# Eight graph-network and feed-forward stages: three interleaved graphs in place of two, with new PSUM banks, engine orders and filler counts

## The diff under test

- Three graphs are in flight, in lanes `a` (g0, one PSUM bank), `e` (f0, g1, f1, g2; two banks) and `l` (f2, g3, f3; five banks). There are 18 rounds: `a` alone, `a` and `e`, 14 with all three, `e` and `l`, `l` alone.
- g0 has its own scratch, mask and transposed tile and a single copy of each; its six gate matmuls of a step go through one bank, each evacuation before the next group, where three banks held them before. The layer norm of g0, which stood ahead by a round, moves into lane `a`.
- In f0 both hidden halves use one bank (two before); g1 turns through one bank instead of two; g1's projection and its source score are one matmul of 129 columns, instead of 128 columns and a separate 128-column matmul. f1 and g2 are laid out over two banks.
- Adjacency copies of ScalarE and mask writes of VectorE are issued in four pieces.
- Every engine has a new order for each kind of round. TensorE's string has 48, 67, 21, 120 and 305 digits in the five kinds of rounds (two fillers each).

The lines below leave out loads, stores, semaphore tables, most of f1 and g2, the bank numbers of the other engines, and all but the first line of each order string.

```diff
 LANES = 2
...
-PE_FIRST = (
-    "ewwwwwwwwwwwwwwwwewwwwwwwweeeeeeeeeewwwwwwwwwwwwwwwwwwwwwwwwwwwwwwweeeeeeeeeewwwwwwwwwwwwwwwwwwwwwww"
...
-PE_LAST = (
-    "lwwwwwwwwwwwwwwwwwwwwwwwwwwwwwwwwwllllwwwwwwwwllllllwwwwwwwwwwwwwwwwwwwwwwwwwwwwwwwwwwwwwwwwwwwwwwww"
...
 PE_TURNS = (
-    "ee7777eeeeelelleleleelllllleeeeeeellll7777llllell7777777777777777777777777777777leellllllllleleeeeel"
...
+    ("ppaaaaaaaaaaaa1111111111111111aaaaaaaaaaa7777777777777777aaaaaaaaaaa7777777777777777a"),
+    ("aeaeeeeaeeaaaeaeeeeeeeeeeeeeeeeeeaeeeeeeeeeeeeaeeeeeeeeeeeeeaeeeeeaa77777777777777777aeeeeaeeeaaaaaeaeeeaeeeea"
...
+    ("llllelallllaeleleae77777777aallaalllllllallaeea7777777777777llelleleeeeeleeeleeeleeeeeellellaeeeeeaeeelllleeel"
...
+    ("lllelllllleeeell77777777777777e777777777777llel77777777777lellllellele22222222222222222222222222222lleelelllll"
...
+    ("lllllllllll777777777777777777777777777lll7777777777llllllll22222222222222222222222222222222222222222llllllll77"
...
 banks = [ctx.enter_context(nc.psum_tensor(f"ps{i}", [P, 512], F32)) for i in range(8)]
-PS, EP, LP = [banks[0:4], banks[4:8]], banks[0:3], banks[3:8]
+EP, AP, LP = banks[0:2], banks[2], banks[3:8]
...
-def halves(turns, early, late, first=None, last=None, prepare=None, keep=None, keep_bank=None):
-
-    for h in range(graphs + 1):
-        run = {"e": phase(early, h) if h < graphs else iter(()), "l": phase(late, h - 1) if h else iter(()),
-               "p": prepare() if prepare and not h else iter(())}
-        for turn in turns if 0 < h < graphs else (last if h else first) or "":
-            if turn == "w":
-                keep(h)
-            elif turn.isdigit():
+def thirds(turns, stages, prepare=None, keep_bank=None):
+
+    for h in range(graphs + 2):
+        run = {lane: phase(stages[n], h - n) if 0 <= h - n < graphs else iter(()) for n, lane in enumerate("ael")}
+        run["p"] = prepare() if prepare and not h else iter(())
+        for turn in turns[min(h, 2) if h < graphs else h - graphs + 3]:
+            if turn.isdigit():
                 keep_bank(int(turn))
             else:
                 next(run[turn], None)
-        for which in "pel":
+        for which in "pael":
             for _ in run[which]:
                 pass
...
+        def g0_columns(g):
+            yield
+            if g:
+                pe.wait_ge(*done("x_first", g - 1))
+            pe.wait_ge(*done("xa_ready", g, T - 1))
+            for t in range(T):
+                last = pe.transpose(ap(P, P, t * P), XLN[:, t, 0:D], ident)
+            last.then_inc(s["xTa_psum"], 1)
...
-            h = XT[g]
+            h = XTA[:, :]
             if k == 0:
                 yield
-                pe.wait_ge(*done("xT_ready", g, G0))
-                rows = [XLN[g][:, t, :] for t in range(T)]
+                pe.wait_ge(*done("xTa_ready", g))
+                rows = [XLN[:, t, :] for t in range(T)]
             else:
                 yield
                 pe.wait_ge(*done("h_ready", g, k - 1))
-                rows = [cut(g, G0_M, N)[:, tile(t)] for t in range(T)]
+                rows = [mid(G0_M)[:, tile(t)] for t in range(T)]
                 for t in range(T):
-                    last = pe.transpose(ep(1, P, P, t * P), h[:, tile(t)], ident)
+                    last = pe.transpose(ap(P, P, t * P), h[:, tile(t)], ident)
                 last.then_inc(s["rows_psum"], 1)
-            mm(ep(0), W("g0_whh")[:, tile(2)], h[:, :]).then_inc(s["gate_psum"], 1)
-            yield
-            mm(ep(2), W("g0_whh")[:, tile(0)], h[:, :], stop=False)
-            if k == 0:
-                yield
-                pe.wait_ge(*done("masks_ready", g))
-                if g:
-                    pe.wait_ge(*done("x_new", g - 1, 3))
-            else:
                 yield
                 pe.wait_ge(*done("rows_ready", g, k - 1))
+            mm(ap(), W("g0_whh")[:, tile(2)], h).then_inc(s["gate_psum"], 1)
+            yield
+            pe.wait_ge(*done("hn_ready", g, k))
             for t in range(T):
                 if t:
                     yield
-                last = mm(ep(1), rows[t], AF[g][:, t, :], start=t == 0, stop=t == T - 1)
+                if k == 0:
+                    pe.wait_ge(*done("masks_ready", g, t))
+                last = mm(ap(), rows[t], MASK[:, t, :], start=t == 0, stop=t == T - 1)
             last.then_inc(s["aggr_psum"], 1)
-            yield
-            pe.wait_ge(*done("hn_ready", g, k))
-            mm(ep(0), W("g0_whh")[:, tile(1)], h[:, :], stop=False)
 
         def g0_gates(g, k):
+            h, ag = XTA[:, :], mid(G0_AG)
+            wgi = M("g0_wgi")[:, tile(k, 3 * D)]
             yield
             pe.wait_ge(*done("aggr_ready", g, k))
-            ag = cut(g, G0_AG, N)
-            wgi = M("g0_wgi")[:, tile(k, 3 * D)]
-            mm(ep(2), wgi[:, tile(0)], ag, start=False).then_inc(s["gate_psum"], 1)
-            yield
-            mm(ep(1), wgi[:, tile(2)], ag).then_inc(s["gate_psum"], 1)
-            yield
-            mm(ep(0), wgi[:, tile(1)], ag, start=False).then_inc(s["gate_psum"], 1)
+            mm(ap(), W("g0_whh")[:, tile(0)], h, stop=False)
+            yield
+            mm(ap(), wgi[:, tile(0)], ag, start=False).then_inc(s["gate_psum"], 1)
+            yield
+            pe.wait_ge(*done("r_ready", g, k))
+            mm(ap(), wgi[:, tile(2)], ag).then_inc(s["gate_psum"], 1)
+            yield
+            pe.wait_ge(*done("u_ready", g, k))
+            mm(ap(), W("g0_whh")[:, tile(1)], h, stop=False)
+            yield
+            mm(ap(), wgi[:, tile(1)], ag, start=False).then_inc(s["gate_psum"], 1)
...
-        def f0_hidden(g, e):
-            for k in range(2):
-                if e:
-                    yield
-                    pe.wait_ge(*done("hid_ready", g, 2 * e - 2 + k))
-                mm(ep(k), W("f0_w1")[:, tile(2 * e + k)], XT[g][:, :]).then_inc(s["hid_psum"], 1)
-
-        def f0_out(g, e):
-            yield
-            pe.wait_ge(*done("hid_ready", g, 2 * e + 1))
-            if e == 0:
-                pe.wait_ge(*done("half_gap", g))
-            else:
-                pe.wait_ge(*done("combined", g, e - 1))
-            for t in range(T):
-                if t:
-                    yield
+        def f0_hidden(g, e, k):
+            yield
+            if e or k:
+                pe.wait_ge(*done("hid_ready", g, 2 * e + k - 1))
+            mm(ep(0), W("f0_w1")[:, tile(2 * e + k)], XT[g][:, :]).then_inc(s["hid_psum"], 1)
+
+        def f0_out(g, e, tiles):
+            for t in tiles:
+                yield
+                if t == 0:
+                    pe.wait_ge(*done("hid_ready", g, 2 * e + 1))
+                    if e == 0:
+                        pe.wait_ge(*done("half_gap", g))
+                    else:
+                        pe.wait_ge(*done("combined", g, e - 1))
                 for k in range(2):
-                    last = mm(ep(2, D, P, t * D), cut(g, F0_HID + (2 * (e % 2) + k) * N, N)[:, tile(t)],
+                    last = mm(ep(1, D, P, t * D), cut(g, F0_HID + (2 * (e % 2) + k) * N, N)[:, tile(t)],
                               W("f0_w2")[:, tile(2 * e + k)], start=k == 0, stop=k == 1)
-            last.then_inc(s["y_psum"], 1)
+            if T - 1 in tiles:
+                last.then_inc(s["y_psum"], 1)
 
...
-            pe.wait_ge(*done("xT_ready", g, G1))
+            pe.wait_ge(*done("xT_ready", g, G1 - 1))
+            for t in range(T):
+                if t == T // 2:
+                    yield
+                last = mm(ep(t // 2, D + 1, P, t % 2 * 256), XT[g][:, tile(t)], M("g1_wf")[:, 0:D + 1])
+                if t % 2:
+                    last.then_inc(s["wh_psum"], 1)
+            yield
+            pe.wait_ge(*done("wh_ready", g))
             mm(ep(0), M("g1_wa2"), XT[g][:, :]).then_inc(s["fj_psum"], 1)
-            yield
-            for t in range(T):
-                if t == T // 2:
-                    yield
-                mm(ep(1, D, P, t * D), XT[g][:, tile(t)], W("g1_w"))
-                last = mm(ep(2, P, P, t * P), XT[g][:, tile(t)], M("g1_wa1"))
-            last.then_inc(s["wh_psum"], 1)
...
+                pe.wait_ge(*done("wh_ready", g, 1))
+            else:
+                pe.wait_ge(*done("p1T_ready", g, t - 1))
             for j in range(T):
-                last = pe.transpose(ep(1 + t % 2, P, P, j * P), cut(g, G1_P + t % 2 * N, N)[:, tile(j)], ident)
+                last = pe.transpose(ep(1, P, P, j * P), cut(g, G1_P + t % 2 * N, N)[:, tile(j)], ident)
             last.then_inc(s["p1T_psum"], 1)
 
...
+                pe.wait_ge(*done("xT_ready", g, F1 - 1))
             if t >= 2:
                 yield
-                pe.wait_ge(*done("sl_shifted", g, t - 2))
-            mm(ep(t % 2), XT[g][:, tile(t)], M("f1_ws"), stop=False)
-            mm(ep(t % 2), ones_bf[:, :], bias_parts[:, :], start=False).then_inc(s["sl_psum"], 1)
+                pe.wait_ge(*done("sl_shifted", g, 0 if t == 2 else t - 1))
```

(96 more changed lines are left out.)

428 lines of the change are left out of this document (212 added, 216 removed).

## The program it belongs to

```python
x   : (16, 512, 128) float32      # 16 graphs of 512 nodes
adj : (16, 512, 512) int32        # 0/1, read by g0, g1, g2
# g0: gated graph network, 3 steps of: m = h @ weight[k]; a = adj-sum of m; h = gru_cell(a, h)
def _gru_cell(inp, h, w_ih, w_hh, b_ih, b_hh):
    gi = inp @ w_ih.T + b_ih
    gh = h @ w_hh.T + b_hh
    i_r, i_z, i_n = jnp.split(gi, 3, axis=-1)
    h_r, h_z, h_n = jnp.split(gh, 3, axis=-1)
    r = jax.nn.sigmoid(i_r + h_r)
    z = jax.nn.sigmoid(i_z + h_z)
    n = jnp.tanh(i_n + r * h_n)
    return (1.0 - z) * n + z * h
# f0: mixture of 8 experts (hidden 256, gelu)      f1: sliced attention, 8 heads, 64 slices
# g1: graph attention, one head, elu               f2: state-space block, chunks of 128
# g2: mean of the neighbours' messages             f3: feed-forward (hidden 512) on routed rows
# g3: masked attention, 4 heads, 2 layers
```

## Baseline

| | |
|---|---|
| time, median of 3 runs | 3326.07 us (3326.05 to 3329.3) |
| profiled execution, span | 3325.0 us |
| TensorE matmul busy | 3186.7 us, 96% (24992 instructions) |
| TensorE weight load busy | 2271.8 us, 68% |
| VectorE busy | 2205.0 us, 66% |
| ScalarE busy | 1787.2 us, 54% |
| GpSimd busy | 630.2 us, 19% |
| chain that ended last | TensorE 72%, VectorE 14%, ScalarE 9%, issue 3% |

### Its profile

One profiled execution on the slowest core, in us unless ns is written; L12 is line 12 of the kernel. 1 busy time (PEld: TensorE's weight loads), 2 busy tenths in 40 slices (PEclk: granted clock), 3 DMA queues, 4 the chain that ended last, 5 costly groups with the idle time before them and its releaser, 6 DMA issues.

```text
span 3325.0 us, 63136 instructions
## 1 busy us (share of the span) xinstructions
PE 3186.7 (96%) x24992; PEld 2271.8 (68%) x24992; DVE 2205.0 (66%) x6966; ACT 1787.2 (54%) x3341; POOL 630.2 (19%) x788
## 2 busy tenths in 40 slices
PE   8899999999999999999999999999999999999999
PEld 5766667666676666667666676666667666666687
DVE  3566667676676766667666676676767676676654
ACT  2346465474646647465574646546465564646534
POOL 0002212031121302212031121302112130121302
PEclk9989999999999999999999999999999999999999
DMA  3000000000000000000000000000000000000000
GB/s 136 1 6 3 17 7 1 23 1 20 5 17 7 1 23 1 17 8 5 19 2 20 4 17 7 1 23 1 20 4 17 7 1 20 1 4 4 1 8 5
DMA packets 28775, 40.72 MB, mean 12 GB/s; under 512 B 1344, under 2 KB 17728, under 8 KB 28224
## 3 DMA queue, kind: packets, MB, share of 16 engines
q1 hardware_dynamic: 28480, 36.67, 3.5%
HBM read 28.28 MB, written 4.19 MB: 10 GB/s over the span
## 4 chain that ended last, share of the span: by engine, by line
PE 72%; DVE 14%; ACT 9%; issue 3%; POOL 1%; DVEq 0%
PE ps L445 59%; ACT scratch L1074 6%; PE ps L909 6%; DVE scratch L1393 4%; DVE scratch L1387 3%; PE ps L454 2%; DVE scratch L1879 2%; DVE scratch L1896 1%; PE ps L1062 1%; POOL scratch L2105 1%; DVE scratch L1390 1%; ACT adjf L1074 1%; PE ps L617 1%; ACT xT L1074 1%; ACT L1074 1%
## 5 line engine op out<-in xcount | busy, mean ns | idle before, releaser
L1074 ACT ACTIVATE scratch<-scratch 128x512 f32<-128x512 f32 (+4 forms) x832 | 567.6, 694 | 139.1 <-DVE scratch L1879 69.1
L445 PE MATMUL ps<-xT,weights_sb 128*128 128x512 f32 x1152 | 565.8, 601 | 7.3 <-ACT xT L1074 7.2
L445 PE MATMUL ps<-scratch 128*128 128x128 f32 (+6 forms) x4608 | 529.1, 379 | 27.1 <-ACT adjf L1074 6.6
L2105 POOL TENSOR_SCALAR scratch<-scratch 128x512 f32<-128x512 f32 x512 | 347.4, 696 | 975.0 <-DVE scratch L1886 975.0
L445 PE MATMUL ps<-weights_sb,scratch 128*128 128x128 f32 (+3 forms) x3840 | 489.3, 277 | 1.4
L445 PEld LDWEIGHTS ps<-weights_sb,scratch 128*128 128x128 f32 (+3 forms) x3840 | 438.3, 182 | 51.4 <-issue 39.3
L445 PEld LDWEIGHTS ps<-scratch 128*128 128x128 f32 (+5 forms) x4608 | 340.6, 160 | 127.0 <-issue 62.6
L1074 ACT ACTIVATE scratch<-ps 128x512 f32<-128x512 f32 (+2 forms) x384 | 212.1, 561 | 330.3 <-PE ps L445 213.7
L2088 POOL TENSOR_TENSOR rstd<-ve,minus_half 128x4 f32<-128x4 f32 x126 | 128.8, 1022 | 1232.1 <-DVE ve L1390 1230.5
L1879 DVE CUSTOM_DVE_ANT_0 scratch<-ps,nomask 128x512 f32<-128x512 f32 x512 | 334.3, 684 | 41.5 <-PE ps L445 40.4
L909 PE MATMUL ps<-weights_sb,scratch 128*128 128x128 f32 x2048 | 308.3, 278 | 29.9 <-ACT adjf L1074 7.8
(11 more groups left out here) (167 smaller groups left out, 4547.8 us busy)
## 6 DMA issues: line engine op xcount, KB each, us to landing
adj<-adj SPq DMA_DIRECT2D x16, 1024.0 KB, 5.8
weights_sb<-weights SPq DMA_DIRECT2D x1, 4605.0 KB, 18.9
x_in<-x SPq DMA_DIRECT2D x16, 256.0 KB, 2.8
scratch<-scratch SPq DMA_DIRECT2D x32, 128.0 KB, 2.3
out<-x SPq DMA_DIRECT2D x16, 256.0 KB, 2.5
scratch<-raw SPq DMA_DIRECT2D x1, 1645.0 KB, 22.3
weights_sb<-weights SPq DMA_DIRECT2D x1, 499.0 KB, 6.0
scratch<-raw SPq DMA_DIRECT2D x1, 384.0 KB, 5.0
```

What stands on the lines that cost most here:

```text
L445: return pe.matmul(o, lhsT, rhs, start=start, stop=stop, **k)
L1074: return act.activation(o, a, func, **k)
L2105: pool.tensor_scalar(p, p, cut(g, G3_RI + n, 1), 1.0, ALU.mult, ALU.mult).then_inc(s["att_p"], 1)
```

## A guess before measuring

TensorE was taken to bound the kernel: 14 steady rounds of about 180 us (169.1 needed, 3.0 fillers, 8 idle) give 2520 us, the edges 523 us, together 3043 us, range 2985 to 3125.

## On the chip

The kernel now needs 4.7% less time.

The kernel after takes 3170.39 us (median of 4 runs, 3164.83 to 3173.81), the kernel before 3326.33 us: a ratio of 0.953 (95% interval 0.9515 to 0.9541), 156 us less. The forecast was 3043 us, with 2985 us as its lower and 3125 us as its upper bound.

What follows compares the result with a forecast made beforehand.

Steps and rivals of the forecast that it cites:

- the mechanism and the sign: Steady rounds: a third independent graph fills TensorE's fillers and idle time, saving about 19 us in each of 14; faster 0.93.
- 170.6 us of needed TensorE work: Steady two-lane round of the kernel before: 198.5 us holds 170.6 needed TensorE work, 20.7 fillers and 7.2 idle.
- 169.1 us of needed work: Steady round of the kernel after: needed TensorE work once the separate score matmul, 1.5 us a round, goes.
- Idle time, forecast at 8: Steady round of the kernel after: 8 us of TensorE idle time kept within about 180 us.
- TensorE bounds the kernel: Rounds with both lanes, kernel before: TensorE busy 2869.2 of 2977.0 us at full clock, VectorE 2044.5, ScalarE 1678.8.
- I had forecast 163 for it: Edge round of e with l: 169.1 less 33 us, with 240 fillers (17) and waits, about 163 us.
- 33 us for lane `a`: The g0 stage: 60 fp32 matmuls of 512 columns, two instructions of about 0.49 us each, plus transposes, some 33 us.
- The first round, 87 us against 62: Edge round with lane a alone: about 62 us, where it took 57.5 before.
- The rival named in the forecast: Steady rounds: evacuation waits with table loads cost 22 us more each, the time ends at 3360 us; slower 0.05.
- Its first half: Shared banks: g0's gates and the experts' hidden halves take turns, each waiting for an evacuation of about 0.7 us.
- Its second half: ScalarE: table loads as three lanes alternate, counted with the evacuation waits in the 22 us more per steady round.

## Review

### Why the direction was right and the size wrong

**The main cause of the gain.** A third graph in flight put its g0 into time in which the other two waited. A steady round (all lanes at work) fell from 198.8 to 186.8 us, and there are 14 in place of 15: 2615 us against 2977. The edge rounds grew from 348 to 557 us, since the pipeline has one stage more to fill and to empty. 362 less 209 is the 153 us between the two profiles. With the fillers of the steady rounds left out of both kernels the rounds take 204.7 and 186.8 us, and TensorE is idle for 22.7 and 11.5 us of them: the gain is in the waits, and not in the smaller number of fillers. What the new engine orders, the merged score matmul and the fewer table loads on ScalarE gave of it was not measured apart from the third lane. The forecast had the mechanism and the sign; it had the gain at 283 us.

**The step that failed: "170.6 us of needed TensorE work".** The forecast took the busy time of TensorE in a steady round of the kernel before, subtracted the busy time of its fillers, and took off 1.5 us for the merged score matmul: 169.1 us of needed work in a round of the kernel after. 95 us of the miss of 129 (3172 profiled against 3043) lie in the 14 steady rounds, 6.8 us each, and nearly all of it in this term: it measured 174.95 by the same subtraction (177.6 busy less 2.67 of fillers), and 175.3 in the kernel after with all steady fillers left out. Idle time, forecast at 8, was 9.2. Subtracting was the mistake, and the kernel before could have told. These are one of its rounds (length, busy time and instructions of each engine, granted clock, DMA), then its fillers and its most frequent wide matmul, of 512 columns, in that round (behind the bar: time that the group covers, mean ns of one, idle time before them):

```profile
780.90:979.80 198.90, 191.72 (x1467) 135.28 (x1466) 136.89 (x434) 111.92 (x209) 39.43 (x50) 1.00 0.04 10
L1066 PE MATMUL ps<-ident_bf 128*128 128x128 bf16 x290 | 20.7, 219 | 0.0
L445 PE MATMUL ps<-xT,weights_sb 128*128 128x512 f32 x72 | 35.4, 601 | 0.5 <-ACT xT L1074 0.5
```

One filler lasts 219 ns, yet 290 of them cover 20.7 us, 71 ns each; a wide instruction lasts 601 ns, yet in a row a new one mostly starts after 430 ns. So neighbours overlap, and a group's time includes its overlap with what stands before and behind it. By the spans of the single instructions, the matmuls that are not fillers cover 175.8 us a round and the fillers 20.7, but both together 191.6: 4.9 us are counted in both. In the round shown, 3.7 us of this are tails of other matmuls under the first filler of a group (there are 27 groups), and 1.1 us are tails of fillers under the next matmul. (The profile models where a matmul ends, so these are its figures, not a direct measurement.) The needed work was thus 175.8 us, and 174.3 without the score matmul, where the forecast had 169.1. The Trainium skill, page "TensorE: Matmul & The Clock Gate", section "Step-by-step: what each phase is for", says that an isolated matmul cannot hide its drain while a stream of them overlaps it; 601 ns for one and 430 ns in a row agree with that. A run agrees as well: with the fillers taken out of the kernel before, its busy time fell by 9.6 us a round and not by 20.7: 4.9 us are the overlap, and 6.2 us are the same matmuls taking longer at a mean clock of 0.96.

The low clock behind the 4.8 us gap at a round's head (0.50, which is 1.2 GHz, for some 6 us) adds to the needed work of the kernel after. This is one group of wide matmuls in 13 of its rounds, and in a round at full clock of the same kernel with that gap filled by fillers:

```profile
L439 PE MATMUL ps<-xT,weights_sb 128*128 128x512 f32 x702 | 382.8, 644 | 9.1 <-ACT xT L1079 8.9
...
L430 PE MATMUL ps<-xT,weights_sb 128*128 128x512 f32 x54 | 27.2, 599 | 0.7 <-ACT xT L1070 0.7
```

With 644 ns in place of 599 for one, the matmuls that are not fillers cover 175.3 us against 173.2: 2.1 us. Gap and low clock together were worth less than that in time. Filling the gap took 13.5 us off the kernel, and the six rounds of it at full clock took 185.2 us each against 186.8: a cost of 1.6 us a round, 22 us in all.

**"TensorE bounds the kernel" was only half true.** With half of one product left out, 64 of TensorE's instructions a round (5.9 us of its busy time), the round got 3.5 us shorter. And the round without lane `a` (the stage g0), where TensorE has 26 us less of needed work, still took 183.0 us, where the full one takes 186.8. I had forecast 163 for it: 136 of work, 17 of fillers, 10 of waits. It had 148.8 us of work, 15.0 of fillers and 19.2 idle. This term was 20 us short: 13 of work and 9 of idle time, less 2 of fillers. Of the 13, 6 are the subtraction and the clock as above, and 7 come from taking off 33 us for lane `a`, where the two rounds differ by 26.2 (g0 is 30 matmuls of 512 columns, 60 instructions, and not 60 matmuls as the forecast has it). The idle time stands in the handovers of the lanes `e` and `l` among each other and with the other engines, the longest 4.8 us; whether these lanes' own chains or this order of the strings set the 183 us was not tested. In the orders run, the third lane cost 3.8 us more than the round without it.

**The first round, 87 us against 62.** Its start: the preparation of fused weights stands ahead of g0, which begins at 29.9 us, where it began at 16.2: 13.7 us. Its length: a gate step with all handovers through one bank. TensorE in the second of the three steps of the kernel before, at full clock (start, us, ..., in brackets the idle time before it):

```profile
30.11 0.66 PE L470 MATMUL ps<-weights_sb,xT 128*128 128x128 f32 x4
30.60 1.88 PE L445 MATMUL ps<-xT,weights_sb 128*128 128x512 f32 x4
32.32 3.60 PE L445 MATMUL ps<-adjf,scratch 128*128 128x512 f32 x8
35.76 1.02 PE L445 MATMUL ps<-xT,weights_sb 128*128 128x512 f32 x2
36.70 2.84 PE L445 MATMUL ps<-scratch,made_sb 128*128 128x512 f32 x6
39.38 3.62 PE L1062 MATMUL ps<-ident_bf 128*128 128x128 bf16 x62
43.11 0.66 PE L470 MATMUL ps<-weights_sb,xT 128*128 128x128 f32 x4
```

and of the kernel after:

```profile
52.22 0.66 PE L471 MATMUL ps<-weights_sb,xT_first 128*128 128x128 f32 x4 [0.43 <-DVE xT_first L1403]
53.57 1.12 PE L439 MATMUL ps<-xT_first,weights_sb 128*128 128x512 f32 x2 [0.69 <-ACT scratch_first L1079]
55.47 3.70 PE L439 MATMUL ps<-mask_first,scratch_first 128*128 128x512 f32 x8 [0.78 <-ACT scratch_first L1079]
59.96 1.13 PE L439 MATMUL ps<-xT_first,weights_sb 128*128 128x512 f32 x2 [0.78 <-DVE scratch_first L1468]
60.92 1.02 PE L439 MATMUL ps<-scratch_first,made_sb 128*128 128x512 f32 x2
62.72 1.12 PE L439 MATMUL ps<-scratch_first,made_sb 128*128 128x512 f32 x2 [0.78 <-ACT scratch_first L1079]
64.69 1.12 PE L439 MATMUL ps<-xT_first,weights_sb 128*128 128x512 f32 x2 [0.85 <-DVE scratch_first L1397]
65.66 1.02 PE L439 MATMUL ps<-scratch_first,made_sb 128*128 128x512 f32 x2
66.52 1.95 PE L1071 MATMUL ps<-ident_bf 128*128 128x128 bf16 x32
68.98 0.66 PE L471 MATMUL ps<-weights_sb,xT_first 128*128 128x128 f32 x4 [0.51 <-DVE xT_first L1403]
```

13.0 us a step against 16.8, in idle times of 0.4 to 0.9 us, one per handover. The third step is 3.8 us longer as well. The first took 22.3 us where it took 13.9, 8.4 more, since there the granted clock was also low (0.70 against 1.00). 13.7, 8.4 and twice 3.8 are the 29.7 us by which this round is longer than the 57.5 before; the forecast's 62 us allowed 4.5. With the preparation cut into nine pieces inside those waits, and fillers there to hold the clock, this round took 72.9 us at a clock of 0.98; with it moved as one block behind the second step the kernel took 3181 us, no less than the 3170 of the kernel after.

**What is settled and what is not.** The gap of 4.8 us at the head of a round looks like the loss, and removing it did not pay in the orders tried: with the layer norm moved a round ahead it vanished, and the kernel took 3218 us, with more time in other waits. With both arrangements ordered by the same search and no fillers in the steady rounds, the one without the gap took 3288 us and the one with it 3252. Which handover of which lane sets the length of a steady round, beyond TensorE's work, was not isolated; other orders cost 3.4 to 8.5 us a round more, and none of those tried cost less. The rival named in the forecast was that evacuation waits of the shared banks, with table loads as three lanes alternate on ScalarE, cost 22 us more in every steady round and make the kernel slower, 3360 us (14 times 22 on top of 3043 would be 3351). Its first half was small: idle time was 1.2 us a round above the forecast. Its second half went the other way: ScalarE loads tables 113 times in the kernel, where it was 204.

### What to carry to other kernels

Where TensorE runs fillers, its needed work is not its busy time less theirs, since they lie over the tails of the matmuls ahead of them: take the time that the other matmuls cover, or take the fillers out in one run and read it together with the granted clock. A further lane pays by the waits that it fills, and pays back one more round to fill and one to empty, so forecast each kind of round by itself, and do not count work taken out of a round as time gained: here a round lost 26 us of TensorE work and only 3.8 us of time. Do not take the longest wait for the loss before a run without it; put preparation in pieces into waits, not as a block ahead of them or among them.

### What the runs showed that was not expected

- The same kind of removal had different effects: without 290 fillers a round the two-lane kernel was 89 us slower (granted clock 0.96 in its rounds), without 42 fillers a round the three-lane kernel was unchanged (3167 against 3170 us; 0.98 in both).
- Fillers placed where waits were estimated did not speed up a bad order much: with 158 of them a round it took 3241 us, without them 3252.
- Three lanes load fewer tables on ScalarE than two, 113 against 204, at 1283 ns each, so 145.0 us in place of 261.7: 7 in a steady round against 13. Every three-lane kernel run had 113, in whatever order of its strings; what brought the number down was not isolated. The Trainium skill, page "ScalarE: Activation LUTs", section "Table sets: the hidden batching unit", advises to batch calls by table set; what the fewer loads alone were worth was not measured here.
